# A depthwise sign convolution on eight cores: one ScalarE comparison placed between two image sums, one image sum moved to VectorE, zero matmuls behind two DMA waits, and one mean matmul placed ahead of the last part of a convolution

## What was changed

The diff does five things. The zero matmuls: 3 more run once pair 1 has landed, 2 more once two of the four DMAs of the first bands have landed (these two get a semaphore of their own, and the first convolution waits for both semaphores), and the one between the first two convolutions is gone. The sum of image 9 moves from ScalarE to VectorE, between the signs and the adds of pair 1. The wait of `bring_means` on VectorE's sums becomes one for the odd image it needs, in every period in which such an image comes. `bring_means(0)` is issued ahead of the last part of layer 0 of pair 1 rather than behind it. And from period 2 on, ScalarE's comparison stands between the two image sums of the period rather than behind them.

```diff
@@ -67,7 +67,8 @@
 STORE_ROWS_PAIRS = {2: 0, 3: 6}
 LOAD_BANDS_PAIRS = {2: 6, 3: 12}
 FIRST_LOAD_BANDS_PAIR, STORE_ROWS_BEHIND = 0, 6
-WARM_UP = (28, 3, 1)
+WARM_UP = (28, 3, 0)
+WAITS_WARM_UP = (3, 2)
 LAST_WARM_UP = 3
 WARM_W = 512
 RING = 2
@@ -75,7 +76,7 @@
 SUMS = 8
 CONSTANTS = 11
 FIRST_ONES = 5
-DVE_SUMMED = (1, 3, 5)
+DVE_SUMMED = (1, 3, 5, 9)
 EDGE_SUMS, NEXT_SUMS = 3, 4
 FIRST_FILLS = 4
 AVERAGERS = 2
@@ -140,6 +141,7 @@
         sum_rows_ready = sem("sum_rows_ready")
         rows_stored = [sem(f"rows_stored{r}") for r in range(ROW_TILES)]
         layer1_loaded = sem("layer1_loaded")
+        upper_bands_loaded = sem("upper_bands_loaded")
         bands_loaded = [sem(f"bands_loaded{g}") for g in range(GROUPS)]
         loaded = [sem(f"loaded{b}") for b in range(BUFFERS)]
         stored = [sem(f"stored{b}") for b in range(BUFFERS)]
@@ -313,7 +315,8 @@
             load(1)
             sp.wait_ge(constants_set, GAPS)
             sp.wait_ge(*rows_stored_up_to(0))
-            load_bands(sp, 0, 0, FIRST_BANDS, bands_loaded[0])
+            load_bands(sp, 0, 0, FIRST_BANDS, upper_bands_loaded, range(0, H // 2, COPIES))
+            load_bands(sp, 0, 0, FIRST_BANDS, bands_loaded[0], range(H // 2, H, COPIES))
             load(2)
             load_bands(sp, 0, FIRST_BANDS, REGION - 1, layer1_loaded)
             sp.wait_ge(first_sums_set, NEXT_SUMS + 1)
@@ -519,10 +522,12 @@
                     for j in range(PAIR):
                         sum_conv(p * PAIR + j)
 
-                sum_images(summed, summed + PAIR)
-                summed += PAIR
+                needed = PAIR if p < SLOTS else PAIR - 1
+                sum_images(summed, summed + needed)
                 if p + SLOTS < PAIRS:
                     compare((p + SLOTS) * PAIR + 1)
+                sum_images(summed + needed, summed + PAIR)
+                summed += PAIR
                 if p == 1:
                     sum_images(summed, summed + PAIR)
                     summed += PAIR
@@ -615,6 +620,8 @@
                 take_means(p)
                 for half in range(HALVES):
                     bit1(p, half)
+                if p == 1:
+                    sum_image(9)
                 for part in vector_parts(p):
                     add(p, part)
         @block.tensor
@@ -647,8 +654,8 @@
                 if p + SLOTS < PAIRS:
 
                     pe.wait_ge(image_sum_ready, act_summed((p + SLOTS + 1) * PAIR - 1))
-                    if p == 0:
-                        pe.wait_ge(dve_sum_ready, len(DVE_SUMMED))
+                    if (p + SLOTS) * PAIR + 1 in DVE_SUMMED:
+                        pe.wait_ge(dve_sum_ready, DVE_SUMMED.index((p + SLOTS) * PAIR + 1) + 1)
                     where, what = means1_and_carried(p), pair_sums[:, p % SUMS, :]
                 else:
                     where, what = means1(p), pair_sums[:, p % SUMS, 0:PAIR]
@@ -674,7 +681,7 @@
                     if layer == 1:
                         pe.wait_ge(layer1_loaded, (H // COPIES + 1) * DMA)
                 if layer == 0 and p % GROUP_PAIRS == 0 and part == 0:
-                    pe.wait_ge(bands_loaded[g], (H // COPIES + (LAYERS if g else 1)) * DMA)
+                    pe.wait_ge(bands_loaded[g], (H // COPIES + LAYERS if g else H // COPIES // HALVES + 1) * DMA)
                 for c in channels:
                     for dx in range(TAPS):
                         at = ((layer * GROUP + c) * TAPS + dx) * PITCH
@@ -698,6 +705,10 @@
             bring_own_mean0(0)
             bring_own_mean0(1)
             warm_up(WARM_UP[1])
+            pe.wait_ge(loaded[1], DMA)
+            warm_up(WAITS_WARM_UP[0])
+            pe.wait_ge(upper_bands_loaded, H // COPIES // HALVES * DMA)
+            warm_up(WAITS_WARM_UP[1])
             for part in range(len(PARTS)):
                 conv(0, 0, part)
                 if part == 0:
@@ -705,8 +716,9 @@
                     bring_own_mean0(3)
             warm_up(WARM_UP[2])
             for part in range(len(PARTS)):
+                if part == len(PARTS) - 1:
+                    bring_means(0)
                 conv(0, 1, part)
-            bring_means(0)
             for p in range(PAIRS):
                 for part in range(len(PARTS)):
                     if p == PAIRS - 2 and part == len(PARTS) - 1:
```

## The program it belongs to

```python
# x: (16, 112, 112, 256) float32; two layers, each with its own 3x3 kernel per channel
def layer(x, kernel):
    xq = sign(group_norm(x, G=32))        # >= 0 gives 1, else -1; 8 channels in a group
    kq = sign(kernel)                     # (3, 3, 256, 1)
    return x + depthwise_conv(xq, kq)     # 'SAME', stride 1, NHWC
out = layer(layer(x, kernel0), kernel1)
```

## The kernel as it stood

| | before |
|---|---|
| time, median of 3 runs | 189.31 us (189.16 to 191.77) |
| the profiled execution: own time, span of its slowest core | 186.91 us, 185.0 us |
| spans of the 8 cores | 182.0 to 185.0 us |
| busy on core 1: PE, DVE, ACT, POOL | 92%, 89%, 82%, 59% |
| PE's share of the chain that ended last | 80% |

### Profiler output for the unedited kernel

One profiled execution on the slowest core, in us unless ns is written; L12 is line 12 of the kernel. 1 busy time (PEld: TensorE's weight loads), 2 busy tenths in 40 slices (PEclk: granted clock), 3 DMA queues, 4 the chain that ended last, 5 costly groups with the idle time before them and its releaser, 6 DMA issues.

```text
span 185.0 us, 5413 instructions; the slowest of 8 cores (182.0 to 185.0 us)
## 1 busy us (share of the span) xinstructions
PE 169.3 (92%) x1643; PEld 153.8 (83%) x1643; DVE 164.6 (89%) x306; ACT 151.8 (82%) x293; POOL 108.3 (59%) x160
## 2 busy tenths in 40 slices
PE   6969697999999999999999999999999999999900
PEld 2348587999999999999999999999999999999700
DVE  6975687999999999999999999999999999999920
ACT  3725789999999999999999999999999999956200
POOL 3795743686666666666566666666666666661400
PEclk9996999999999999999999999999999999999995
DMA  5999999999999999999999999999999999998681
GB/s 137 241 252 253 253 282 253 282 254 243 329 323 288 359 333 278 356 317 251 357 347 329 336 322 301 290 306 360 340 340 312 344 397 363 355 334 304 226 268 47
DMA packets 9740, 54.85 MB, mean 296 GB/s; under 512 B 1619, under 2 KB 1622, under 8 KB 9714
## 3 DMA queue, kind: packets, MB, share of 16 engines
q1 hardware_dynamic: 9472, 54.13, 94.6%
q10 hardware_dynamic: 242, 0.41, 0.6%
HBM read 28.19 MB, written 26.31 MB: 295 GB/s over the span
## 4 chain that ended last, share of the span: by engine, by line
PE 80%; DMA 5%; issue 3%; ACT 3%; DVE 3%; SPq 1%; ACTq 0%; POOL 0%; DVEq 0%; POOLq 0%
PE slots L681 77%; PE slots L655 3%; DMA bands<-band_rows 2%; DMA band_rows<-rows 2%; ACT unread L455 1%; ACT unread L465 1%; DVE pairs L612 1%; DMA row_taps<-k 1%; DVE signs L605 1%; SPq L281 1%; DVE rows L266 0%; PE slots L641 0%; ACT compared L492 0%; DVE means L597 0%; DVE row_taps L545 0%
## 5 line engine op out<-in xcount | busy, mean ns | idle before, releaser
L681 PE MATMUL slots<-signs,bands 113*128 113x224 bf16 x1536 | 157.4, 260 | 3.7 <-DVE signs L605 2.3
L681 PEld LDWEIGHTS slots<-signs,bands 113*128 113x128 fp8e4 x1536 | 144.9, 99 | 12.0 <-issue 4.7
L605 DVE SCALAR_TENSOR_TENSOR signs<-slots,pairs 112x448 bf16<-112x448 f32 x128 | 79.3, 683 | 0.5 <-PE slots L655 0.4
L612 DVE TENSOR_TENSOR pairs<-pairs,slots 112x448 f32<-112x448 f32 x126 | 71.9, 616 | 0.0
L455 ACT ACTIVATE unread<-pairs 112x896 bf16<-112x896 f32 x61 | 57.3, 947 | 2.9 <-DMA pairs<-x 1.5
L465 ACT ACTIVATE unread<-slots 112x896 bf16<-112x896 f32 x60 | 54.4, 912 | 5.3 <-PE slots L681 4.7
L429 POOL TENSOR_SCALAR steep<-pairs,means 112x896 bf16<-112x896 f32 x30 | 30.3, 1011 | 33.4 <-DVE means L597 33.4
L492 ACT ACTIVATE compared<-pairs,means 112x896 bf16<-112x896 f32 x30 | 31.0, 1035 | 3.2 <-DVE means L597 3.2
L369 POOL TENSOR_SCALAR signs<-steep 112x896 bf16<-112x896 bf16 x30 | 28.4, 948 | 4.6 <-POOL steep L429 4.6
L369 POOL TENSOR_SCALAR signs<-compared 112x896 bf16<-112x896 bf16 x30 | 28.6, 952 | 0.0
L386 POOL TENSOR_TENSOR pair_sums<-pair_sums,conv_sums 112x2 f32<-112x2 f32 x30 | 5.8, 195 | 16.8 <-ACT unread L465 16.8
(11 more groups left out here) (41 smaller groups left out, 30.2 us busy)
## 6 DMA issues: line engine op xcount, KB each, us to landing
pairs<-x SPq DMA_DIRECT2D x32, 784.0 KB, 26.8
out<-pairs SPq DMA_DIRECT2D x30, 784.0 KB, 27.1
bands<-band_rows SPq DMA_DIRECT2D x12, 148.7 KB
out<-pairs SPq DMA_DIRECT2D x3, 392.0 KB, 5.2
band_rows<-rows SPq DMA_DIRECT2D x4, 152.2 KB
out<-pairs ACTq DMA_DIRECT2D x1, 392.0 KB, 7.5
bands<-band_rows SPq DMA_DIRECT2D x4, 74.6 KB
bands<-band_rows SPq DMA_DIRECT2D x4, 74.2 KB
```

The source lines that it names most:

```text
L605: nc.vector.scalar_tensor_tensor(sign_of(1, i, channels), slot_of(i)[:, channels, :], minus_mean1(i), item(i)[:, channels, :], ALU.subtrac ...
L612: nc.vector.tensor_tensor(where, where, taken, ALU.subtract).then_inc(added, 1)
L681: last = nc.tensor.matmul(slots[:, p % SLOTS, c, 0:PAIR * W], bands[:, g % BAND_RING, at:at + M], signs[layer][:, p % RING, c, :, dx:dx + ...
```

## On the chip

New time over old: 1.0148, so slower.

The changed kernel is slower: 191.56 us (191.17 to 192.42) against 189.24 us (188.21 to 191.77), a ratio of 1.0148 with a 95% interval of 1.0089 to 1.0206.

What follows compares the result with a forecast made beforehand. TensorE was taken to bound the kernel from 31 us on; start gains of 1.0 (dropped-clock cores only), 0.2 and 0.4 us end compute 0.6 to 1.6 us earlier, partly lost in draining: 1 us off 189.3, so 188.3 us, within 187.0 to 189.9.

Steps and rivals of the forecast that it cites:

- The step that failed: Later periods: bound by TensorE's 48 matmuls, should stay as they are; no change in time counted.
- the rival: Every period: comparison makes ScalarE wait for means, TensorE waits 0.1 us in each of 28, about 191.5 us; no own chance.
- some of the gain would be lost while they drain: End: last store, issued at 176.91 us, lands 7.5 us later while DMA engines drain; loss not sized separately.
- The start: Before 31 us: a few waits to gain, compute ends 0.6 to 1.6 us earlier.
- The zero matmuls: Wait for first bands: keep clock up, worth up to 1.6 us; counted 1.0 us on dropped-clock cores, nothing on others.
- Image 9 on VectorE: Ahead of third mean: frees 0.95 us of ScalarE, VectorE gets 1.05 us more, its signs limit next; counted 0.4 us.

## Review

### Why the prediction was wrong

The forecast was 188.3 us, 1 us below the kernel before, and the kernel takes 191.56 us, 2.3 us above it.

**The main cause is the place of ScalarE's comparison.** Between the two image sums, it leaves one image sum of 0.93 us between itself and the sums of the convolutions. The mean lets the comparison start, the comparison lets the image sum start, then come the two convolution sums, whose total is the input of the next mean. This ring takes 5.17 us, where TensorE's 48 matmuls and one mean take 4.87 us, so each of 28 periods became 0.29 us longer, 8.1 us in all. The order put back alone brought the kernel from 1.0148 to 0.9977 times the time of before; the order alone, in the kernel before, made it 1.0292 times, with a period of 5.16 us. With 0.65 us of summing taken out behind the comparison the period fell from 5.17 to 4.92 us, and with the same amount taken out ahead of it, it stayed at 5.17 us.

**The step that failed** is "later periods are bound by TensorE's 48 matmuls and should stay as they are": it put the moved comparison at nothing, where it cost 0.29 us in each of 28 periods. The step was true of the kernel before, whose trace had hardly a gap on TensorE, but a full engine says nothing about how much slack the rings beside it have. Most of that slack could be read from the same trace: the ring mean, comparison, two sums, total, mean has 0.32 us of waiting for TensorE on ScalarE in a period on core 1, and the comparison starts 0.51 us after the means copy, as the other image sum still runs. The changed kernel needs 0.30 us there. So the slack is some 0.5 us, and an image sum of 0.93 us doesn't fit into it: an estimate of 0.93 less 0.53, 0.4 us per period. That is more than the 0.29 us that was measured, and four times the 0.1 us of the rival.

**The rival of the prediction** named this very mechanism, ScalarE waiting for the means in each period and the convolution sums coming late, with 0.1 us per period and 191.5 us. The mechanism was right, but its time lay outside the stated range, it had no chance of its own, and its size was three times too small. That its time agrees with the measured one is luck: 28 times 0.1 us is 2.8 us, and the 8.1 us that the periods really took were met by 1.2 us of gain at the start and by the slack of the DMA engines, which that sum leaves out.

**The DMA engines hid part of the loss.** The prediction said only that some of the gain would be lost while they drain. In fact they are behind up to the end on most cores of the kernels with short periods. In the kernel before, five cores end 6.2 to 8.1 us after the issue of their last store (core 1 8.1 us, with the issue at 176.91 us), the three others 4.2 to 4.3 us; in the changed kernel it is 4.0 to 4.5 us on all. With 12 pairs' stores cut to one channel of eight, the kernel with the order put back fell from 189.9 to 184.89 us, while the changed kernel stayed at 191.95 us. So without the backlog the order costs 7.1 us. With it, it costs 1.7 us by the medians of the kernels with and without the order put back, and 3.2 us by their ratios to the kernel before, 1.0148 and 0.9977. In the kernel before with the order alone changed it costs 4.8 us, of which its later third mean, 1.5 us in one execution, may be a part. The Trainium skill, page DMA: Bandwidth & Descriptors, section Issuing engines are not separate DMA queues, says that DMAs run on the same 16 DMA engines and interleave, whichever engine started them. The trace agrees: the last store is issued from ScalarE's queue, and core 1 still ends 8.1 us after it behind the others' backlog, and 4.5 us without it.

**The start gained what was forecast on average, not core by core, and it did not pay.**
- The zero matmuls were to keep the clock up. Between 13.6 and 17.2 us the granted clock is 1.00 on all eight cores (it was 0.50 to 0.63 on four of them, cores 1, 2, 3 and 7). But on cores 1, 4, 5, 6 and 7 it falls later, after TensorE has waited for the first mean, which needs the late pair 2. (In the kernel before it fell there too on cores 0, 4 and 5.) Cores 0, 2 and 3 wait as well, 0.75 to 1.45 us for the mean and 1.22 us behind it, and keep the full clock; what decides between them was not found. Core 7 of the changed kernel (after the clock: DMA share and GB/s):

```profile
13.60:17.20 3.60, 3.57 (x37) 3.21 (x34) 1.68 (x2) 2.32 (x8) 2.83 (x9) 1.00 0.98 237
17.20:21.80 4.60, 2.13 (x14) 1.40 (x13) 3.36 (x6) 3.06 (x6) 2.61 (x5) 0.73 1.01 255
21.80:31.20 9.40, 9.20 (x74) 7.88 (x73) 7.09 (x13) 6.69 (x14) 4.22 (x7) 0.77 1.03 293
```

```profile
19.09 0.33 PE L662 MATMUL slots<-pair_sums,averager 112*112 112x4 f32 x2 [1.76 <-DVE pair_sums L581]
...
21.24 5.42 PE L688 MATMUL slots<-signs,bands 113*128 113x224 bf16 x30 [0.70 <-DVE signs L610]
```

  30 matmuls take 5.42 us there; core 1 of the kernel before, at the full clock, ran them in 3.06 us. On cores 1 and 7 the slow stretch was moved rather than removed. Over the profiled executions of all six kernels with the new start the clock falls between 12 and 16 us on 4 of 48 cores, with the old start (two kernels) on 11 of 16; between 19 and 26 us it falls on 26 of 48 and on 6 of 16.
- Image 9 on VectorE was counted at 0.4 us. On core 1 of the kernel before, the third mean comes 6.04 us after the second and the fourth 4.90 us after the third; with the order put back these are 5.2 and 5.21 us. Together 0.5 us, and the sign of the two parts is as predicted: ScalarE's wait is gone, and VectorE's signs become the next limit.
- The third mean is 1.2 us earlier over the eight cores, where 0.6 to 1.6 us were forecast. That is an average of very unlike cores: 0.1 us later to 3.9 us earlier on the four where the clock had dropped, forecast at 1.6 us, and 1.2 us later to 2.4 us earlier on the others, forecast at 0.6 us. In the six executions with the new start the mean over the cores is 30.5 to 31.4 us, in the two with the old one 31.7 and 33.2 us, so an earlier third mean is shown, and its size only roughly. But with the order put back the whole kernel has a ratio of 0.9977 (0.993 to 1.0023). The period is 4.92 rather than 4.87 us there, since every eighth one takes 5.21 us, 1.0 us over the run; in such a period VectorE starts its signs 0.3 us late with no releaser in the trace, and TensorE waits for them. Why the kernel before has none of 5.21 us (it has one of 5.09 us, as this one has besides) was not found. That the backlog of the stores takes the rest is likely, and not shown.

**How a reader could be misled by the page.** TensorE's busy share rose from 92% to 93% while it was starved, and the chain of waits gave it 78% of the span. A matmul's record is 261 ns long on average where the weight loads start 98 ns apart, so the records overlap: in the period of core 7 from 62.7 us on the matmuls leave a gap of 0.1 us ahead of the mean, where the weight loads stand still for 0.33 us. The Trainium skill, page Perfetto Trace Analysis, section Identifying the Most-Contended Engine, says that the busy share of matmuls is not a good measure of how close a kernel is to its limit, and names that of the weight loads as one to use instead. The trace agrees: it fell from 83% to 81% of the span. The clearest sign was another: which group waits, and for whom. The comparison's wait for its mean went from 3.2 to 18.1 us, and the weight loads' idle time ahead of the mean's matmul from 3.2 to 10.0 us.

### What to carry to other kernels

Where engines work in a ring (a mean lets work start whose result is the input of the next mean), add up the ring, by the durations and the gaps of one period, before an instruction is moved into it: its slack is what is left of the bottleneck engine's period, and anything longer is paid in every period. The order of independent work on an engine matters by which side of the ring's wait it stands on: ahead of it, it fills a wait; behind it, it lengthens the ring. And where the DMA engines are full throughout, a compute change can look smaller than it is: the order was worth 7.1 us with fewer bytes moved, and 1.7 to 3.2 us with all of them. To see what such a change is worth, time it once with fewer bytes moved.

### What was not expected of the hardware

- The kernel with the order put back is held by its DMA engines at the end as well as by TensorE: with 8.4 MB of 54.9 MB less to move it takes 4 to 5 us less (0.976 rather than 0.9977 times the time of before), though its period is 4.92 us with either. The same was not timed in the kernel before, whose DMA engines are as busy (a share of 0.98 from 150 to 165 us on core 1).
- In the kernel with the order put back, one wait of 2.02 us for a load cost 3.4 us in two periods of core 7: 1.8 us in the first, and 1.6 us in the second, where the granted clock was 0.57 for 4 us and 24 matmuls took 3.9 us. They take 2.3 to 2.5 us elsewhere. Core 6 of the kernel before shows the same: a wait of 2.11 us, then periods of 6.76 and 6.47 us.
- On all eight cores at once the granted clock from 31 to 178 us is 1.00 in the changed kernel, and 48 matmuls of 224 columns take 4.71 us in steady state by their weight loads, 98 ns each.
